# Softmax denominators from TensorE, an earlier index copy and a pairwise final sum in a one-core attention and graph kernel

### What does this kernel compute?

```python
x = x + window_attention(_ln_c(x))     # 8x8 windows, shifted by 4, 8 heads of 16
#   attn = q k / 4 + bias + mask;  attn = softmax(attn, -1);  out = attn v;  out = Wproj out + b
t = tokens(x)                          # 32,768 tokens of 128
h = (_ln_t(t) @ W_gat)                 # 4 heads x 4 experts: a row of a node
# graph attention over 524,288 edges and 32,768 self loops, softmax by destination
agg = segment_sum(h[src] * alpha, dst) + b_gat
scores = layernorm(agg).mean(over heads); top 2 of 4 experts, softmax -> gates g
out = sum over experts of g[e] * (gelu(x @ W1[e] + b1[e]) @ W2[e] + b2[e])
x = x + out
```

### Which lines change?

The softmax's division moves. The exponentials go to the transposes undivided; a matrix of ones and zeros (`head_ones`) times the transposed exponentials gives each head's denominators in the layout of the attention output, ScalarE makes the inverse by Ln and Exp(-x), and VectorE multiplies at the eviction from PSUM that ScalarE did by a copy. A round has 22 uses of the two banks in place of 20. Sort slot 1 stands ahead of the projection's eviction, and `inverse_sum` is gone. In the gather stage the copy of a chunk's indices is issued halfway through the chunk before. In the last stage one reduction over five planes becomes three additions. Left out below: renumbered uses, semaphores' names, the calls of the loops.

```diff
@@ -81,6 +82,9 @@
         region = (i >= WS - SS) * (2 * (kind // 2)) + (j >= WS - SS) * (kind % 2)
         masks[kind] = np.where(region[:, None] != region[None, :], -100.0, 0.0)
     put("shift_mask", np.tile(masks.transpose(1, 0, 2).reshape(L, 4 * L), (2, 1)))
+    c64 = np.arange(P) % (P // 2)
+    put("head_ones", (c64[None, :] // (2 * DK) == p[:, None] // L) &
+        ((c64[None, :] // DK) % 2 == np.arange(P)[None, :] // (P // 2)))
     put("row_base", np.stack([p * EC - 1, EDGES + p * TC - 1], 1))
     put("earlier", (np.arange(NE)[None, :] < np.arange(NE)[:, None]).reshape(1, NE * NE))
     return c
...
@@ -632,27 +636,24 @@
                 e.tensor_tensor(pr, pr, row_max[:, g].rearrange("p w h -> p (w h)").unsqueeze(2)
                                 .broadcast_to([P, 32, L]), ALU.subtract).then_inc(centered, 1)
 
-            def inverse_sum(g):
-                if not has_n:
-                    pass_over(e, probs_ready, t * 2 + g, 1)
+            def normalize(g, u):
+                if not has_c:
                     return
-                e.wait_ge(exp_ready, t * 2 + g + 1 + OPEN)
-                own.step(e.tensor_reduce(row_sum[:, g], prob[g][:, :, :, :], AX, ALU.add))
-                own.settle()
-                own.step(e.reciprocal(row_inv[:, g], row_sum[:, g]))
-                own.settle()
-                pr = prob[g][:, :, :, :].rearrange("p w h s -> p (w h) s")
-                e.tensor_tensor(pr, pr, row_inv[:, g].rearrange("p w h -> p (w h)").unsqueeze(2)
-                                .broadcast_to([P, 32, L]), ALU.mult).then_inc(probs_ready, 1)
-
+                wait_full(e, t, u)
+                e.wait_ge(inverse_ready, t * 2 + g + 1 + OPEN)
+                e.tensor_tensor(ot[:, 8 * g:8 * g + 8].rearrange("p w i j -> p (w i j)"), bank[:, 6 + u % 2, :],
+                                inv[g][:, :], ALU.mult).then_inc(evac[u % 2], 1)
+
+            normalize(0, 0)
             scores(0)
             if t:
                 sort_slot(d, t, 0)
-            inverse_sum(0)
+            normalize(1, 4)
+            sort_slot(d, t, 1)
             if has_c:
                 for j in range(2):
 
-                    wait_full(e, t, 6 + j)
+                    wait_full(e, t, 8 + j)
                     e.wait_ge(strip_saved, t - 3 + OPEN)
                     pr = bank[:, 6 + j, :].rearrange("p (i c) -> p i c", c=W)
                     rws = slice(4 * j, 4 * j + 4)
...
@@ -661,17 +662,16 @@
                                            old[:, rws, SS:W], ALU.add, ALU.add)
                     e.scalar_tensor_tensor(x1[par][:, rws, 0:SS], pr[:, :, W - SS:W], vec[:, 6:7],
                                            old[:, rws, 0:SS], ALU.add, ALU.add).then_inc(evac[j], 1)
-            sort_slot(d, t, 1)
             scores(1)
             sort_slot(d, t, 2)
             if has_c:
                 for j in range(2):
 
-                    wait_full(e, t, 18 + j)
+                    wait_full(e, t, 20 + j)
                     nd = node[par][:, 4 * j:4 * j + 4, :]
                     e.tensor_copy(nd[:, :, 0:GC],
                                   bank[:, 6 + j, 0:4 * GC].rearrange("p (r c) -> p r c", c=GC)).then_inc(evac[j], 1)
-                    wait_evac(e, t, 18 + j)
+                    wait_evac(e, t, 20 + j)
                     own.step(e.tensor_tensor(node_att[:, j].rearrange("p r (k c) -> p r k c", k=2),
                                              nd[:, :, 0:GC].unsqueeze(2).broadcast_to([P, 4, 2, GC]),
                                              att_s[:, :].rearrange("p (k c) -> p k c", k=2).unsqueeze(1)
...
@@ -784,6 +784,15 @@
                         free(u)
 
                     e.wait_ge(pt_evac[(wp - 1) % 2], t * 4 + 2 * g + (wp - 1) // 2 + 1 + OPEN)
+                    if wp == 4:
+
+                        free(u + 1)
+                        for hh in range(2):
+                            for v in range(2):
+                                m = e.matmul(bank[64 * hh:64 * hh + 64, 6 + (u + 1) % 2, :],
+                                             con("head_ones")[:, 64 * v:64 * v + 64], pt[:, :, hh, 64 * v:64 * v + 64],
+                                             start=v == 0, stop=v == 1)
+                        m.then_inc(full[(u + 1) % 2], 1)
                     for w in (2 * wp - 2, 2 * wp - 1):
                         for hh in range(2):
                             for v in range(2):
...
@@ -924,12 +934,14 @@
                     e.activation(pt[:, 2 * wp:2 * wp + 2], bank[:, 4 + b, :].rearrange(
                         "p (w h t) -> p w h t", w=2, h=2), ACT.Copy).then_inc(pt_evac[b], 1)
 
-            def copy_attention(g, u):
+            def inverse_denominators(g, u):
                 if not has_c:
+                    pass_over(e, inverse_ready, t * 2 + g, 1)
                     return
                 wait_full(e, t, u)
-                e.activation(ot[:, 8 * g:8 * g + 8], bank[:, 6 + u % 2, :].rearrange(
-                    "p (w i j) -> p w i j", i=WS, j=WS), ACT.Copy).then_inc(evac[u % 2], 1)
+                e.activation(inv[g][:, :], bank[:, 6 + u % 2, :], ACT.Ln).then_inc(evac[u % 2], 1)
+                wait_evac(e, t, u)
+                e.activation(inv[g][:, :], inv[g][:, :], ACT.Exp, scale=-1.0).then_inc(inverse_ready, 1)
 
             def centered_copy(n, u0):
                 for j in range(2):
...
@@ -959,29 +971,29 @@
                 e.activation(prob[g][:, :, :, :], prob[g][:, :, :, :], ACT.Exp).then_inc(exp_ready, 1)
 
             copy_transposed(0)
-            copy_attention(0, 0)
+            inverse_denominators(0, 1)
             if has_m:
                 if not isinstance(t, int) or t > 0:
 
                     e.wait_ge(xn_done, t * 4 - 2 + OPEN)
-                centered_copy(0, 1)
+                centered_copy(0, 2)
             copy_transposed(1)
             exponentials(0)
-            copy_attention(1, 3)
+            inverse_denominators(1, 5)
             if has_m:
-                log_variance(0, 4)
-                inverse_std(0, 4)
+                log_variance(0, 6)
+                inverse_std(0, 6)
             else:
                 pass_over(e, rstd_ready, t * 4, 2)
             if has_c:
 
                 e.wait_ge(xn_done, t * 4 + OPEN)
-                centered_copy(1, 8)
+                centered_copy(1, 10)
             if has_n:
                 for g in range(2):
                     if back:
                         turn_act(e, turns, True, range(4 * g, 4 * g + 4))
-                    wait_full(e, t, 10 + g)
+                    wait_full(e, t, 12 + g)
                     for half in range(2):
 
                         rws = slice(64 * half, 64 * half + 64)
...
@@ -1276,14 +1288,19 @@
             e.activation(rw[:, 0:20], sums[:, :, :, 1:].rearrange("p q h j -> p (q h) j"), ACT.Copy)
             e.activation(rw[:, 20:24], run_max[:, :, 1:], ACT.Copy).then_inc(rows_done, 1)
 
-        def chunk_pool(e, c, par, i, col):
+        def copy_indices(e, par, col):
+            e.tensor_copy(idx[par][:, :], keys[1][:, bass.ds(col, U)].bitcast(I32)).then_inc(idx_ready, 1)
+
+        def chunk_pool(e, c, par, i, col, more=True):
 
             e.wait_ge(edge_used, c - 1 + OPEN)
-            e.tensor_copy(idx[par][:, :], keys[1][:, bass.ds(col, U)].bitcast(I32)).then_inc(idx_ready, 1)
             e.wait_ge(idx_ready, c + 1 + OPEN)
-
             e.sem_inc(idx_taken, 1)
             for j in range(U):
+                if more and j == U // 2:
+
+                    e.wait_ge(edge_used, c + OPEN)
+                    copy_indices(e, 1 - par, col + U)
                 e.indirect_dma_start(gath[par][:, j, :], None, node_rows,
                                      bass.IndirectOffsetOnAxis(ap=idx[par][:, j:j + 1].bitcast(U32), axis=0)
                                      ).then_inc(gathered[par], 16)
...
@@ -1503,9 +1520,12 @@
                                 ALU.mult).then_inc(weighed, 1)
 
                 e.wait_ge(weighed, n + 1 + OPEN)
+                e.tensor_tensor(yo[b][:, 0:2, :], yo[b][:, 0:2, :], yo[b][:, 2:4, :], ALU.add).then_inc(paired, 1)
+                e.wait_ge(paired, n * 2 + 1 + OPEN)
+                e.tensor_tensor(yo[b][:, 0, :], yo[b][:, 0, :], yo[b][:, 1, :], ALU.add).then_inc(paired, 1)
+                e.wait_ge(paired, n * 2 + 2 + OPEN)
                 e.wait_ge(fin_saved, n - DEEP + 1 + OPEN)
-                e.tensor_reduce(fin[b][:, :], yo[b][:, :, :].rearrange("c e t -> c t e"), AX,
-                                ALU.add).then_inc(fin_ready, 1)
+                e.tensor_tensor(fin[b][:, :], yo[b][:, 0, :], yo[b][:, NE, :], ALU.add).then_inc(fin_ready, 1)
                 if more and k in (1, 3, 5):
                     gates_dve(e, g + 1, 1 - par, i + 1 + par, k // 2)
 
```

TensorE's calls of a round, new numbers of use:

```diff
-            attend(1, 3)
+            attend(1, 4)
...
                         wait_evac(e, t, 0)
-                        wait_evac(e, t, 3)
-                    free(6 + j)
```

(79 more changed lines are left out.)

9 lines of the change are left out of this document (5 added, 4 removed).

### What does the profiler show before the change?

How to read it: one execution, slowest core, us unless ns; L and a number is a source line. 1 busy time by engine, 2 the same in 40 slices (tenths; PEclk the granted TensorE clock), 3 DMA queues, 4 the chain that set the end, 5 groups by cost and what they waited for, 6 DMA issues and landing times.

```text
span 8381.6 us, 47959 instructions
## 1 busy us (share of the span) xinstructions
PE 2890.6 (34%) x14234; PEld 1443.6 (17%) x14234; DVE 3885.8 (46%) x4181; ACT 1783.3 (21%) x2553; POOL 4782.3 (57%) x4952
## 2 busy tenths in 40 slices
PE   2557766666312121221212122121212212100578
PEld 2334444443101000000100010000000000000123
DVE  5998888888424223332422333231111212112699
ACT  1334554444111111111111111111111111100000
POOL 0111111211577777777777777777777777776641
PEclk8778888888656565666666566665656656555555
DMA  1001100000222222222222222221111111111455
GB/s 49 19 25 31 32 27 30 27 30 22 61 51 70 52 72 55 68 67 56 67 56 72 55 68 67 56 62 30 40 34 36 35 35 40 28 26 20 140 187 174
DMA packets 284769, 455.20 MB, mean 54 GB/s; under 512 B 121214, under 2 KB 204382, under 8 KB 262366
## 3 DMA queue, kind: packets, MB, share of 16 engines
q1 hardware_dynamic: 134760, 395.02, 13.0%
q0 software_dynamic: 147648, 56.99, 6.8%
q10 hardware_dynamic: 2208, 1.05, 0.0%
HBM read 231.29 MB, written 221.42 MB: 54 GB/s over the span
## 4 chain that ended last, share of the span: by engine, by line
POOL 50%; issue 19%; DVE 3%; PE 2%; DMA 0%; POOLq 0%; ACT 0%; DVEq 0%; ACTq 0%
POOL gath L1287 49%; PE bank L1529 2%; DVE yo L1502 1%; POOL got L1568 1%; DVE fin L1507 0%; POOL idx L1282 0%; DMA gate_rows<-gate_dram 0%; DMA gate_dram<-turned_gates 0%; DVE s L1463 0%; DVE sc L1438 0%; POOL first L1717 0%; DVE s L1436 0%; DVE sc L1450 0%; DVE sc L1442 0%; DVE sc L1457 0%
## 5 line engine op out<-in xcount | busy, mean ns | idle before, releaser
L1287 POOL DMA_INDIRECT gath<-node_rows,idx x4352 | 4162.4, 956 | 1361.7 <-issue 1306.1
L1249 PE MATMUL bank<-xm,w_s 128*128 128x512 f32 x1024 | 628.0, 763 | 3924.7 <-ACT scratch_i L1266 3912.2
L1205 DVE TENSOR_TENSOR adst_in<-bank,gath 128x256 f32<-128x256 f32 x68 | 53.4, 786 | 3058.5 <-DMA gath<-node_rows,idx 3058.5
L1249 PEld LDWEIGHTS bank<-xm,w_s 128*128 128x128 f32 x1024 | 227.6, 241 | 4314.1 <-ACT scratch_i L1266 4167.8
L1269 ACT ACTIVATE bank<-diff 128x256 f32<-128x256 f32 x68 | 26.4, 388 | 4051.1 <-DVE diff L1222 4051.1
L1035 POOL TENSOR_TENSOR scratch_i<-xc,dst_f 128x480 f32<-128x480 f32 x64 | 86.2, 1347 | 1303.9 <-ACT dst_f L952 1303.9
L1192 DVE TENSOR_SCALAR scratch_i<-bank,b_s 128x512 f32<-128x512 f32 x256 | 190.3, 750 | 934.0 <-PE bank L1256 538.4
L1256 PE MATMUL bank<-scratch_i,w_s 128*128 128x512 f32 x1024 | 503.2, 645 | 150.0 <-DVE scratch_i L1192 95.3
L1529 PE MATMUL bank<-gate_rows,choose 4*128 4x512 f32 x512 | 447.0, 1065 | 59.4 <-DVE yo L1502 50.2
L1266 ACT ACTIVATE scratch_i<-bank,b_s 128x512 f32<-128x512 f32 x512 | 344.9, 686 | 255.4 <-PE bank L1249 254.6
L1046 POOL TENSOR_TENSOR x<-xc,dst_f 128x512 f32<-128x512 f32 x64 | 127.6, 2014 | 401.5 <-ACT dst_f L952 401.5
(11 more groups left out here) (215 smaller groups left out, 5754.4 us busy)
## 6 DMA issues: line engine op xcount, KB each, us to landing
gath<-node_rows,idx POOLq DMA_INDIRECT x4352
y_dram<-scratch_i SPq DMA_DIRECT2D x64, 1024.0 KB, 3.9
yo<-y_dram SPq DMA_DIRECT2D x64, 1024.0 KB, 5.2
edge_rows<-rows SPq DMA_DIRECT2D x68, 768.0 KB, 3.4
line<-moved SPq DMA_DIRECT2D x21, 2048.0 KB, 7.0
moved<-line SPq DMA_DIRECT2D x20, 2048.0 KB
scratch_i<-in_x SPq DMA_DIRECT2D x64, 256.0 KB, 2.7
x_dram<-x SPq DMA_DIRECT2D x64, 256.0 KB, 2.2
```

Of the source, the lines that this page charges most:

```text
L1249: e.matmul(bank[:, k % 2, :], w1_s[:, k // 2, P * (k % 2):P * (k % 2) + P], xm[par][:, :], start=True, stop=True).then_inc(up_full, 1)
L1287: e.indirect_dma_start(gath[par][:, j, :], None, node_rows, bass.IndirectOffsetOnAxis(ap=idx[par][:, j:j + 1].bitcast(U32), axis=0)).then_ ...
```

### How long did it take before?

| what | value |
|---|---|
| median of 3 runs | 8385.45 us (8373.65 to 8385.57) |
| profiled execution, its own time | 8383.43 us |
| its span | 8381.6 us |
| busy in all: TensorE, VectorE, ScalarE, GpSimd | 2890.6, 3885.8, 1783.3, 4782.3 us |
| rounds, 500 to 1000 us: VectorE, TensorE busy | 451.4, 328.7 us, granted clock 0.84 |
| gathers, 2181 to 7722 us: VectorE, GpSimd busy | 1443.9, 4179.0 us, granted clock 0.60 |
| last stage, 7790 to 8382 us: VectorE, TensorE busy | 541.3, 450.8 us, granted clock 0.50 |
| reciprocal L642 / eviction L660, mean | 353 / 723 ns |
| one attention of a round: first transpose, end of the output's copy | at 1317.76, 1325.3 us |
| an ordinary gap between two gathers | 0.30 us |
| L1529, from one of its 8 instructions a block to the next | 0.855 us |
| a product of 128x2048 (L1502) / of 128x512 (L1475), mean | 2278 / 693 ns |

### What did the forecast say?

VectorE was taken to bound the rounds, GpSimd the gathers, and TensorE the last stage after the change. Savings of 140, 34 and 88 us sum to 262 us, giving 8123 us; predicted 8120 us, range 8035 to 8205 us.

### Faster or slower?

The edit saved 3.1% of the run time.

The changed kernel takes 8118.76 us (median of 4 runs, 8116.18 to 8122.33) against 8384.33 us before: ratio 0.9686, 95% interval 0.9669 to 0.9703, 265.6 us less. The forecast was 8120 us.

What follows compares the result with a forecast made beforehand.

Steps and rivals of the forecast that it cites:

- 140 + 34 + 88: Predicted savings in us: 140 in the rounds, 34 in the gather stage, 88 in the last stage.
- That VectorE sets the pace of the rounds: Rounds: VectorE, busy nine tenths of the time, sets the pace; of 262 us net relief about 140 us are left.
- The stall for the longer attention: Rounds: four products of about 1 us, plus Ln and Exp, stall VectorE 2 to 3 us a group in two of three.
- moving the projection's eviction behind the sort slot: Every third round: the eviction, now behind the sort slot, starts the chain to the node product later; no separate size.
- The index copy, 34 us: Gather stage, bound by GpSimd: the copy stays, in mid-chunk, so 0.5 us is saved 67 times, 34 us.
- TensorE's 6.84 us a block: Last stage: TensorE becomes the bound; 15.5 us of gate arithmetic less 3 us hand-over saves 12.5 us for seven groups, 88 us.
- The strongest way to a slower kernel: Rounds: the longer attention chain stalls each of 34 over 12 us, more than all savings, 8410 us; slower 0.02.

### Why the total was right though its three terms were not

The main cause of the 266 us: VectorE paced the first stage, and the change took 317 us of softmax sums, reciprocals and products from it for 44 us of products at the eviction, which brought 176 us. With this part alone the kernel took 8204.56 us in place of 8380.81. The index copy alone brought 43 us (8337.83 us) and the pairwise final sum alone 39 us (8341.95 us). The forecast of 262 us, 140 + 34 + 88, met 267 us, 176 + 54 + 37, in the traces because its errors cancelled: 36 and 20 us too little, 50 us too much. That the total came out is luck.

**That VectorE sets the pace of the rounds, and that much of what it is relieved of won't come out: right.** The account closes. The prediction took 307 us of work off and put 45 on, for the 62 groups of its window; the stage has 64, 316.8 us off and 44.0 on, 272.8 net. VectorE's other instructions became 19.2 us slower (see the last section), and 6.5 us more are overlaps of neighbouring instructions, which rows count twice: VectorE was busy 247.1 us less up to the first gather (1881.5, now 1634.4). Its idle time grew by 70.7 us: 36.8 for the inverse, 22.1 more before the scores' eviction, 11.3 more before the projection's, 6.7 more for the node product, less 6.2 that had stood before the instructions taken away. That leaves 176.4 us, as measured. The prediction gave back about 120 us, nearly all as one stall; the runs gave back 96, in four waits and in slower instructions, of which it had named two.

**The stall for the longer attention, 2 to 3 us a group in two of three rounds: over-sized.** At 2.5 us that is some 113 us; it is 36.8 us for 64 products, 0.6 us each. The step that failed was the price of the four products of ones that each attention got, 1 us each, taken from products with 128 output columns. These have 64, and four took 1.94 us together: they made the attention 2 us longer and not 4. That is what kept the wait small, for the slack was used up: with the products of ones done twice they took 5.42 us, these waits were 169.8 us, 2.7 us a product at the eviction, and the kernel was 127 us slower (8246.09 us). With half of them it was not faster (8127.38 us).

**That moving the projection's eviction behind the sort slot starts the node product's chain later and costs time: the cost is there and small, the gain of the same move was left out.** With the sort slot back behind the eviction the kernel took 8214.85 us, 96 us more (88.5 us in the rounds of the traces), and VectorE waited 127.5 us for the projection in place of 21.2. The cost is 6 us: the wait for the node product was 178.8 us with the slot put back, and is 184.8. In some rounds of the changed kernel the eviction does start that chain, as the prediction said: in one of them VectorE evicts the projection from 1145.44 us, TensorE centres that strip from 1147.98, and the copy of the node product can start at 1168.33, after 13.2 us of waiting. In others, with 7.9 us of waiting, TensorE stands before transposes until the sort step asks for them.

**The index copy, 34 us: right in kind, small in size.** 0.76 us go at each of 67 boundaries, but the copy costs only 0.11 us in mid-chunk, not 0.25. 67 times 0.65 is 44 us, and the mean of eleven profiles with the new copy lies 44 us under the mean of three with the old one.

**That TensorE's 6.84 us a block becomes the bound of the last stage and the hand-over costs 3 us a group: wrong in the hand-over.** A group of 8 blocks lost 10.9 us of TensorE's time where 3 were assumed (14.8 us before, one group of each trace). Counted from the end of TensorE's first block, VectorE must do 6 blocks of 5.0 us and 14.5 us of gate arithmetic, 44.5 us, before the next group's gates are there, while TensorE's next 6 blocks take 41 us. The gate arithmetic did not leave the path; it was only overlapped in part. Then follow the transposition and a write and a read through memory, whose landing TensorE awaited for 5.6 us, where this wait had been 0.6 us. So 37 us came out and not 88. Two runs show it from both sides. With an addition of 1.2 us a block left out of VectorE's work the kernel was 33 us faster, which a stage bound by TensorE alone would not have been, and TensorE's wait for the gates inside the stage fell from 22.4 to 0.3 us. With the gates computed after blocks 0, 2 and 3 and transposed ahead of block 6 it took 8077.66 us, 41 us less, with no work changed.

**The strongest way to a slower kernel, over 12 us of stall a round: no sign of it in this order.** The waits grew by 70.7 us, 2 us a round. But the order matters: with only the first product at the eviction moved behind the scores the kernel took 8309.63 us, 191 us more than the changed one though still less than the kernel before, and VectorE waited 228 us for the inverses in place of 37. TensorE had stood 220 us, in place of 32, before the products that centre the next strip, for the bank which that product empties (500 to 2000 us).

### What carries over to other kernels?

When an engine that sets the pace is relieved, work out separately for each stage when the thing that the next engine needs will be ready, not only how long each engine is busy: in the last stage both had about 55 us of work a group and the group took 65, and the same work in another order saved 41 us. A new wait can be filled with independent work moved in front of it, as with the sort slot (96 us). And a total that matches a forecast proves nothing about its terms; each stage's length in the trace does.

### What did the runs show of the hardware?

VectorE's and GpSimd's instructions with two SBUF inputs hold each other up here, and the one that starts first isn't slowed. In the changed kernel's timeline two sort steps of 128x2048, 2.28 us each when alone, take 3.35 and 3.24 us while two of GpSimd's products run (1209.66 to 1214.66 us), and these take 2.5 us each, where the shortest of their kind in this trace took 1.26:

```profile
1207.99 2.28 DVE L423 TENSOR_TENSOR key_b<-key_a 128x2048 f32<-128x2048 f32 x1
...
1209.66 5.00 POOL L1058 TENSOR_TENSOR x<-xc,dst_f 128x512 f32<-128x512 f32 x2 [7.97 <-ACT dst_f L964]
...
1210.19 3.35 DVE L424 TENSOR_TENSOR key_b<-key_a 128x2048 f32<-128x2048 f32 x1
...
1213.57 3.24 DVE L423 TENSOR_TENSOR key_a<-key_b 128x2048 f32<-128x2048 f32 x1
```

Over the whole trace the 566 large sort instructions took 988.2 us before and 1007.5 us after, 19.3 us more, while the subtraction of the maximum took 1.1 us less (147.8, now 146.7). The change shifted which of them meet GpSimd's: of the 242 sort instructions of 128x2048, 38 took over 2.45 us, where 20 did before, and in front of each of these a product of GpSimd was already running. The other way round it is GpSimd that waits. Where its product starts after the sort step (33 overlaps of over 0.3 us in the changed kernel, 19 before), the sort step stayed under 2.45 us. In the kernel before a product of 128x16 that takes 0.22 us alone took 2.29 when it started 0.07 us after such a step:

```profile
1118.32 2.28 DVE L419 TENSOR_TENSOR key_a<-key_b 128x2048 f32<-128x2048 f32 x1
1118.39 2.29 POOL L1038 TENSOR_TENSOR scratch_i<-xc,dst_f 128x16 f32<-128x16 f32 x1
```

The Trainium skill's page "SBUF — State Buffer", "Who interferes with whom", says that a VectorE instruction with two SBUF inputs contends with a GpSimd instruction that reads SBUF; the rows agree, with about 1 us for each of the two sort steps. The small products of 128x16 on GpSimd, which took 1131 and 920 ns on average before, take 406 and 380 ns, while its large ones became slower (128x480 from 1347 to 1510 ns, 128x512 from 2014 to 2092 ns); together they took 345.1 us before and 279.6 after. That this comes from the other meetings with VectorE fits the rows; no run tests it.

Products with 64 output columns that go into the two halves of a bank's partitions cost half of one with 128: in the changed kernel's timeline four of them, 128 x 64 x 512, took 1.94 us, as long as two of 128 x 128 x 512 (1.98 us). The Trainium skill's page "TensorE: Matmul & The Clock Gate", "Part 3: Packing small matmuls — row/col tiling", says that matmuls on separate column groups of the array run at the same time; the trace agrees for these four. When each was done twice, the eight took 5.42 us and not 3.9.

```profile
1177.28 1.94 PE L792 MATMUL bank<-pt,cst 128*64 128x512 f32 x8
...
1181.64 1.98 PE L754 MATMUL bank<-scratch_i,cst 128*128 128x512 f32 x4
```

TensorE's products right behind longer waits were slower. Those that centre the next strip took 702 ns an instruction with 31.8 us of waits before them in all in the changed kernel, 728 with 44.2 us in the kernel with half the products of ones, and 1084 with 220.2 us in the kernel with the first product at the eviction moved behind the scores (500 to 2000 us each). And less work on TensorE did not make the kernel faster: with half the products of ones the granted clock was 0.88 in place of 0.89 in the stretch from 500 to 1000 us, and the kernel took 8127 us in place of 8119, a difference within the scatter of its runs.

A small copy between two indirect DMAs on GpSimd costs less than its length: 0.24 us of copy widened the gap by 0.11 us.
